# Five late slot tiles as fp32 one-hot matmuls, in place of four in three bfloat16 parts, and a weights' table built without GpSimd

### What is the reference?

```python
x = x + tanh(g_xattn) * attention(layernorm(x), ctx)     # 8 x 256 tokens, D = 128, keys through a cosine
xf = layernorm(x).reshape(2048, 128)
probs = softmax(xf @ Wg); vals, idx = top_k(probs, 2); w = vals / sum(vals)
for k in range(2):                                       # 8 experts, 256 slots each; a pick beyond them is dropped
    pos = cumsum(one_hot(idx[:, k])) - 1 + counts
    keep = pos < 256
    combine += w[:, k] * keep
for e in range(8):                                       # H = 512
    out += combine[:, e] * (gelu(xf @ W1[e] + b1[e]) @ W2[e] + b2[e])
return x + tanh(g_ffn) * out                             # all fp32
```

### Which lines change?

`LATE` goes from 4 to 5, so that 11 tiles are scattered and the late tiles belong to experts 5 (one), 6 and 7. The late rows are used as fp32, straight from `ys`, against fp32 one-hots; the split into bfloat16 parts is gone. Seven of the ten half one-hots are found by VectorE as float16 and widened by ScalarE after each expert's `weigh_b`, the other three are written by VectorE as fp32. `tile_hot` on GpSimd is gone: VectorE multiplies the weight parts into `half_hot` and then into the expert one-hot. The last `lane_hot` quads are made in smaller pieces, and the weights' matmuls stand between the two halves of expert 0's first steps.

```diff
-    LATE = 4
+    LATE = 5
+    FOUND_AHEAD = 7
+    LANE_PIECES = ((0, 2), (2, 4), (4, 6), (6, 7), (7, 8))
...
-            def slots_hot():
-                pool.wait_ge(half_hot_ready, 1)
-                pool.wait_ge(token_hot_ready, 1)
-                for u in range(ST):
-                    last = pool.tensor_tensor(by_half(tile_hot)[:, :, :, u, :], hot_of,
-                                              half_hot[:, :, u, :].unsqueeze(2).broadcast_to([P, QUADS, E, QUAD]), ALU.mult)
-                last.then_inc(tile_hot_ready, 1)
...
+            def widen(n):
+                act.wait_ge(late_found, n + 1)
...
+                act.activation(late_hot[n].rearrange("p (g q) j -> p g q j", q=QUAD),
+                               late_find[:, n % 2, :, :, :].rearrange("p g j q -> p g q j"), ACT.Copy).then_inc(late_found_hot, 1)
...
+                if 1 <= e <= FOUND_AHEAD:
+                    widen(e - 1)
...
-            keep_warm(15)
-            pe.wait_ge(weight_hot_ready, SPLIT)
-            for n in range(T * TOP_K):
...
+            keep_warm(18)
+            def weight_table(n0, n1):
+                pe.wait_ge(weight_hot_ready, SPLIT)
+                for n in range(n0, n1):
...
             def turn_up_half(h):
...
+                weight_table(h * T * TOP_K // ST, (h + 1) * T * TOP_K // ST)
...
             def add_late(e, c):
...
-            for t in range(CT):
-                    for i in tiles:
-                        for part in range(SPLIT):
-                            last = pe.matmul(late_bank[c][:, t * D:(t + 1) * D], late_hot[i][:, (c * CT + t) // QUAD, :, t % QUAD],
-                                             late_part[:, i, part, :], ...
+                pe.wait_ge(ys_ready, e + 1)
+                for i in tiles:
...
+                    for t in range(CT):
+                        n = c % (CHUNKS // 2) * CT + t
+                        last = pe.matmul(late_bank[c][:, t * D:(t + 1) * D], late_hot[2 * i + c // (CHUNKS // 2)][:, n, :],
+                                         ys[:, e, j % ST, :], ...
...
-            add_late(E - 2, 0)
-            add_late(E - 2, 1)
-            add_late(E - 1, 0)
-            add_late(E - 2, 2)
-            add_late(E - 1, 1)
-            add_late(E - 2, 3)
+            for c in range(CHUNKS):
+                for e in range(SCATTERED // ST, E - 1):
+                    add_late(e, c)
+                if c == 2:
+                    add_late(E - 1, 0)
+                    add_late(E - 1, 1)
             add_late(E - 1, 2)
             add_late(E - 1, 3)
...
+            def weigh_half(i, part):
+                dve.tensor_tensor(half_weight[:, i, :, :, :], half_hot[:, :, :, :], quads(part[:, :], ST),
+                                  ALU.mult).then_inc(half_weight_ready, 1)
+            def weigh_slots(i):
+                dve.wait_ge(half_weight_ready, i + 1)
+                for u in range(ST):
+                    last = dve.tensor_tensor(weight_hot[:, :, i, :, :].rearrange("p g (e u) q -> p g e u q", u=ST)[:, :, :, u, :],
+                                             hot_of, half_weight[:, i, :, u, :].unsqueeze(2)
+                                             .broadcast_to([P, QUADS, E, QUAD]), ALU.mult)
+                last.then_inc(weight_hot_ready, 1)
...
             for h in range(ST):
                 copy_xeT_half(h)
+            dve.wait_ge(weight_psum, 1)
+            dve.tensor_reduce(slot_weights[:, :, :], weight_ps.rearrange("p k s j -> p k j s"), AX.X,
+                              ALU.add).then_inc(slot_weights_ready, 1)
...
-                if e >= SCATTERED // ST:
-                    split_late(e)
+            for n in range(E, 2 * LATE):
+                find_late(n)
```

More of the change, by code:

```diff
@@ L158, in build @@
         lane_hot = sb("lane_hot", [P, QUADS, P, QUAD], F16)
-        tile_hot = sb("tile_hot", [P, QUADS, SLOT_TILES, QUAD], F16)
         token_hot = sb("token_hot", [P, QUADS, SLOT_TILES, QUAD], F16)
@@ L164, in build @@
         split_rest = sb("split_rest", [P, T * TOP_K])
+        half_weight = sb("half_weight", [P, SPLIT, QUADS, ST, QUAD], BF16)
         weight_hot = sb("weight_hot", [P, QUADS, SPLIT, SLOT_TILES, QUAD], BF16)
@@ L174, in build @@
         late_lane = sb("late_lane", [P, LATE, T], F16)
-        late_part = sb("late_part", [P, LATE, SPLIT, D], BF16)
-        late_rest = sb("late_rest", [P, ST, D])
+        late_find = sb("late_find", [P, 2, T // QUAD // 2, P, QUAD], F16)
         gather_at = sb("gather_at", [P, SLOT_TILES], I32)
@@ L192, in build @@
                     for half in (v[:, :, :].rearrange("p t d -> p (t d)"), khatT[:, :]) for i in range(CHUNKS // 2)]
-        late_hot = [part.rearrange("p (g j q) -> p g j q", j=P, q=QUAD) for one in (qT, yT)
-                    for part in (one[:, 0:N // 2].bitcast(BF16), one[:, N // 2:N].bitcast(BF16))]
+        flat = lambda one: one[:, :, :].rearrange("p t d -> p (t d)")
+        late_hot = [part.rearrange("p (t j) -> p t j", j=P)
+                    for part in [one[:, half * N // 2:(half + 1) * N // 2] for one in (qT, yT, flat(rows), flat(x1))
+                                 for half in range(2)]
+                    + [one[:, :, :, :].rearrange("p a h s -> p (a h s)") for one in (probs, probsT)]]
         result = x_in
@@ L232, in build @@
         weighed_b_ready, late_step, late_hot_ready = sem("weighed_b_ready"), sem("late_step"), sem("late_hot_ready")
-        part_step, late_part_ready = sem("part_step"), sem("late_part_ready")
+        late_found, late_found_hot = sem("late_found"), sem("late_found_hot")
         rows_stored, pads_stored, picks_filled = sem("rows_stored"), sem("pads_stored"), sem("picks_filled")
@@ L237, in build @@
         warm_ready, exp_top_ready = sem("warm_ready"), sem("exp_top_ready")
-        token_hot_ready, tile_hot_ready = sem("token_hot_ready"), sem("tile_hot_ready")
+        token_hot_ready, half_weight_ready = sem("token_hot_ready"), sem("half_weight_ready")
         lane_hot_ready, table_psum = sem("lane_hot_ready"), sem("table_psum")
@@ L462, in _ @@
             weights()
-            slots_hot()
             def gather(j):
@@ L599, in weigh_b @@
                 last.then_inc(weighed_b_ready, 1)
+            def widen(n):
+                act.wait_ge(late_found, n + 1)
+                if n == 4:
+                    act.wait_ge(rows_stored, 16 * 2 * len(STORE_GROUPS))
+                if n == 6:
+                    act.wait_ge(picks_filled, 16 * (T // 8 + len(STORE_GROUPS)))
+                act.activation(late_hot[n].rearrange("p (g q) j -> p g q j", q=QUAD),
+                               late_find[:, n % 2, :, :, :].rearrange("p g j q -> p g q j"), ACT.Copy).then_inc(late_found_hot, 1)
             weigh_b(0)
@@ L796, in _ @@
             last.then_inc(table_psum, 1)
-            keep_warm(15)
-            pe.wait_ge(weight_hot_ready, SPLIT)
-            for n in range(T * TOP_K):
[L800 to L803, removed]
+            keep_warm(18)
+            def weight_table(n0, n1):
+                pe.wait_ge(weight_hot_ready, SPLIT)
+                for n in range(n0, n1):
+                    last = pe.matmul(weight_ps[:, n % TOP_K, :, :], lane_hot[:, n // QUAD, :, n % QUAD],
+                                     weight_hot[:, n // QUAD, :, :, n % QUAD], start=(n == 0), stop=(n == T * TOP_K - 1))
+                if n1 == T * TOP_K:
+                    last.then_inc(weight_psum, 1)
             def turn_up_half(h):
@@ L875, in add_late @@
                 tiles = range(max(e * ST - SCATTERED, 0), (e + 1) * ST - SCATTERED)
-                if c == 0:
-                    pe.wait_ge(late_part_ready, e - SCATTERED // ST + 1)
-                    pe.wait_ge(late_hot_ready, 2 * (tiles[-1] + 1))
-                for t in range(CT):
-                    for i in tiles:
-                        for part in range(SPLIT):
-                            last = pe.matmul(late_bank[c][:, t * D:(t + 1) * D], late_hot[i][:, (c * CT + t) // QUAD, :, t % QUAD],
-                                             late_part[:, i, part, :], start=(t == 0 and i == 0 and part == 0),
-                                             stop=(t == CT - 1 and i == LATE - 1 and part == SPLIT - 1))
+                pe.wait_ge(ys_ready, e + 1)
+                for i in tiles:
+                    n = 2 * i + c // (CHUNKS // 2) + 1
+                    if n <= FOUND_AHEAD:
+                        pe.wait_ge(late_found_hot, n)
+                    else:
+                        pe.wait_ge(late_hot_ready, n - FOUND_AHEAD)
+                    j = SCATTERED + i
+                    for t in range(CT):
+                        n = c % (CHUNKS // 2) * CT + t
+                        last = pe.matmul(late_bank[c][:, t * D:(t + 1) * D], late_hot[2 * i + c // (CHUNKS // 2)][:, n, :],
+                                         ys[:, e, j % ST, :], start=(t == 0 and i == 0),
+                                         stop=(t == CT - 1 and i == LATE - 1))
```

(63 more changed lines are left out.)

### What does the profiler show before the change?

One profiled execution on the slowest core, in us unless ns is written; L12 is line 12 of the kernel. 1 busy time (PEld: TensorE's weight loads), 2 busy tenths in 40 slices (PEclk: granted clock), 3 DMA queues, 4 the chain that ended last, 5 costly groups with the idle time before them and its releaser, 6 DMA issues.

```text
span 110.5 us, 2350 instructions
## 1 busy us (share of the span) xinstructions
PE 98.1 (89%) x789; PEld 78.1 (71%) x789; DVE 71.5 (65%) x273; ACT 54.5 (49%) x136; POOL 71.8 (65%) x116
## 2 busy tenths in 40 slices
PE   4499999989999898999789779999999999999940
PEld 1148775548788887883346559989988987999940
DVE  0058999945878687999987238554653737533860
ACT  0464777997696994677000253763583484100000
POOL 7996997995498976546617777777777777200000
PEclk9999999999999999999999999999999999999998
DMA  2999999999100529056601333333311112159836
GB/s 57 207 322 350 370 330 330 325 332 327 33 3 3 190 90 295 4 185 191 191 6 47 95 95 104 119 98 107 101 47 47 47 47 71 30 141 388 316 113 190
DMA packets 20893, 17.53 MB, mean 159 GB/s; under 512 B 1233, under 2 KB 18002, under 8 KB 20882
## 3 DMA queue, kind: packets, MB, share of 16 engines
q1 hardware_dynamic: 19154, 14.05, 40.9%
q0 software_dynamic: 1152, 2.89, 8.6%
q10 hardware_dynamic: 576, 0.46, 1.8%
HBM read 11.36 MB, written 6.03 MB: 157 GB/s over the span
## 4 chain that ended last, share of the span: by engine, by line
PE 42%; DVE 15%; DMA 14%; POOL 10%; issue 7%; ACT 7%; SPq 1%; POOLq 1%; DVEq 0%; ACTq 0%
PE bank L859 9%; DMA khatT<-picks 7%; PE bank L840 6%; POOL picks L480 5%; DMA keys_in<-in_keys 4%; PE bank L634 4%; PE bank L697 3%; PE bank L655 3%; PE bank L640 3%; DMA picks<-ys,scatter_at 3%; DVE lane_hot L1081 3%; PE bank L686 2%; ACT probs L542 2%; DVE shared L918 2%; DVE x L957 2%
## 5 line engine op out<-in xcount | busy, mean ns | idle before, releaser
L466 POOL DMA_INDIRECT shared<-tokens,gather_at x16 | 15.9, 994 | 7.1 <-issue 4.6
L607 ACT ACTIVATE hid<-bank,keys_in 128x256 f32<-128x256 f32 x32 | 13.1, 470 | 14.2 <-PE bank L840 12.2
L859 PE MATMUL bank<-w,hid 128*128 128x128 f32 x128 | 16.2, 280 | 0.6 <-ACT hid L607 0.6
L859 PEld LDWEIGHTS bank<-w,hid 128*128 128x128 f32 x128 | 14.9, 191 | 2.3 <-issue 2.2
L480 POOL DMA_INDIRECT picks<-ys,scatter_at x12 | 12.4, 1033 | 3.7 <-issue 3.4
L840 PE MATMUL bank<-xeT,w 128*128 128x256 f32 x56 | 13.2, 379 | 0.0
L655 PE MATMUL bank<-warm_up,ones 128*128 128x512 f16 x41 | 11.6, 414 | 1.5 <-POOL warm_up L342 1.5
L840 PEld LDWEIGHTS bank<-xeT,w 128*128 128x128 f32 x56 | 10.1, 190 | 1.1
L597 ACT ACTIVATE weighed_b<-b_all,slot_weight 128x128 f32<-128x128 f32 x16 | 5.5, 399 | 9.7 <-DVE slot_weight L1140 9.7
L1152 DVE COPY xeT<-bank 128x256 f32<-128x256 f32 x7 | 3.0, 424 | 9.2 <-PE bank L830 9.2
L697 PE MATMUL bank<-v,probsT 128*128 128x128 f32 x64 | 8.5, 276 | 0.3 <-DVE x L957 0.3
(11 more groups left out here) (155 smaller groups left out, 219.3 us busy)
## 6 DMA issues: line engine op xcount, KB each, us to landing
w<-in_W SPq DMA_DIRECT2D x4, 512.0 KB, 7.7
w<-in_W SPq DMA_DIRECT2D x8, 256.0 KB, 7.3
x_in<-in_x SPq DMA_DIRECT2D x4, 256.0 KB, 6.7
picks<-zeros SPq DMA_DIRECT2D x2, 512.0 KB, 6.9
tokens<-x SPq DMA_DIRECT2D x2, 512.0 KB, 3.2
tokens<-rows SPq DMA_DIRECT2D x2, 512.0 KB, 3.1
picks<-x SPq DMA_DIRECT2D x2, 512.0 KB, 4.6
v<-picks SPq DMA_DIRECT2D x2, 512.0 KB, 4.1
```

The source lines that it names most:

```text
L466: pool.indirect_dma_start(out=xe[:, j, :], out_offset=None, in_=tokens[:, :], in_offset=bass.IndirectOffsetOnAxis(ap=gather_at[:, j:j + 1] ...
L607: last = act.activation(hid[:, e % 2, c, :], up_bank[e % 2][c // 2][:, c % 2 * CAPACITY:(c % 2 + 1) * CAPACITY], ACT.Gelu_apprx_tanh, bias ...
L859: last = pe.matmul(down_bank[e % 2][:, h * D:(h + 1) * D], hid[:, e % 2, c, h * P:(h + 1) * P], w2[:, e, c, :], start=(h == 0 and c == 0), ...
```

### How long did it take before?

| what | value |
|---|---|
| median of three runs (lowest to highest) | 113.35 us (112.36 to 113.97) |
| the profiled execution, and its span | 112.58 us, 110.5 us |
| busy share of TensorE, VectorE, ScalarE, GpSimd | 89%, 65%, 49%, 65% |
| first gather starts; last gather starts | 58.16 us; 77.67 us |
| `weighed_b` of expert 0 starts (ScalarE) | 62.23 us, two in 0.69 us |
| `hid` of expert 0 starts (ScalarE) | 64.85 us |
| last two scatters start | 92.18 us, 93.45 us |
| first load of `picks` issued; fourth chunk's add starts | 96.90 us; 105.58 us |
| granted clock of TensorE, mean | 0.997 |

### What did the forecast say?

TensorE was taken to end last: late adds 7.9 us longer, less 0.75 us of earlier start and about 0.5 us at the last sum, move the end by about 6.6 us, to 120.0 us; range 117.8 to 121.6.

### Did it help?

The kernel now needs 5.9% more time.

The change makes the kernel slower: 119.12 us median (118.71 to 119.38) against 112.92 us for the kernel before in the same comparison, a ratio of 1.059 with a 95% interval of 1.054 to 1.063. The ratio compares fast runs alone, so it is larger than the ratio of these two medians (1.055). The profiled execution took 118.71 us with a span of 117.0 us, 6.5 us more than the span before.

The account below looks back on a forecast made before the run.

Parts of the forecast that it names:

- The price of an fp32 matmul: In TensorE's late adds after the last expert: 0.232 us each as in down, 80 matmuls 18.6 us, 7.9 us more.
- The picks: At the kernel's end: one scatter less, at 1.27 us, brings them some 2.4 us earlier, so their path no longer ends last.
- The experts' pace: In the expert loop: TensorE sets the pace, which stays as it was; widening fits into ScalarE's waits.
- The early gain: Before the experts: token table and first gather about 1.2 us earlier, of which expert 0 gets about 0.75 us.
- The other side: In the late adds: fp32 at one record each, 0.116 us, 9.3 us in all, kernel about 110.8 us; chance of faster 0.05.

### Why was the prediction right?

The kernel is slower because TensorE, which ends last, does the late adds (the one-hot matmuls behind the last expert, for the slot tiles that aren't scattered) in 80 fp32 matmuls that take 17.88 us, where 192 bfloat16 matmuls take 10.73 us (measured with the former late adds put back into the changed kernel). This is 7.15 us more. The late adds start 0.19 us earlier, and the last chunk's sum, no longer queued behind the third's, comes 0.39 us sooner behind them. The sum is 6.57 us, and the spans of the two profiled executions differ by 6.5 us. TensorE's granted clock was 1.00 of 2.4 GHz during the late adds of both, so the clock has no part in it.

- **The price of an fp32 matmul.** The forecast took it from the experts' `down` matmuls, of the same shape and type, at 0.232 us each. Measured are 0.2235 us, 17.9 us in place of 18.6 us for 80. The step held; the term was 0.7 us too large, because the first of the 16 records of a `down` takes 0.18 us to the next start and the others 0.11 us, and a long run of late adds keeps the shorter pace. One fp32 matmul is four times a bfloat16 one (0.2235 against 0.0559 us), so it costs more than the three bfloat16 parts it replaces (0.168 us). The Trainium skill, FP8 and Floating Point Precision, section TensorE Precision Notes, says that true FP32 takes 4 passes through the array; the trace agrees, with a ratio of 4.0.
- **Both halves of the late change cost.** With the changed early part kept, four tiles in bfloat16 parts took 0.997 of the time before, five tiles 1.021, four tiles in fp32 1.031, and with five in fp32, the whole change, it is 1.059. In the late stage alone the type costs 3.6 us with four tiles, and the fifth tile another 3.6 us in fp32.
- **The order of the adds** isn't the cause: with it kept and the rows in bfloat16 parts, the span was 4.7 us shorter.
- **The picks.** The forecast had them come about 2.4 us earlier, off the path. Their load was issued 4.06 us earlier, and VectorE waited for TensorE's banks for 10.1 us. The path held and the size didn't: the last scatter started 2.89 us earlier (90.56 against 93.45 us), and from its start to the load it was 2.28 us in place of 3.45 us.
- **The experts' pace.** The forecast kept it, with ScalarE's widening of the one-hots in waits that are there anyway. An expert takes 3.97 us in both kernels, and ScalarE's wait for `up` fell from 1.75 us to 0.71 us. The step held.
- **The early gain was mis-sized.** The forecast had the first gather 1.2 us earlier and gave 0.75 us of it to the experts, so 0.45 us to the weights' table, which now lies behind the gathered halves. The gather came 1.32 us earlier and the experts 0.19 us; 0.11 us of both was there before any changed code ran, so the change itself gave 1.21 us and left 0.08 us. The weights' table took 1.13 us and not 0.45 us. The larger piece is the wait for its result: ScalarE computes weighed_b ahead of the first hid, and hid started 1.59 us behind the second `up` half in place of 0.75 us. A smaller piece is weight_hot: VectorE's six operations read the expert one-hot in steps of eight elements and took about 0.5 us each, 3.2 us in all, where three operations took 1.10 us before. With the one-hot copied into steps of one beforehand the experts started 0.37 us earlier, and the wait for weighed_b stayed.
- **Two misses cancel, by luck.** The late stage was 0.7 us shorter and the early gain 0.56 us smaller than forecast, so the total is nearer than its terms. The time itself, 119.12 us against 120.0 us, is 0.9 us off, about half of it because the forecast started from 113.35 us, the median of three runs, and the kernel before took 112.92 us in the comparison.
- **The other side**, a faster kernel, would have needed fp32 adds at one record each, 9.3 us. TensorE's timeline shows two records for each, 0.112 us apart.

### What carries over to other kernels?

Price a change of type on TensorE by the pace of a group of the same type and shape in the same trace, start to start, and count records against the matmuls in the code: here fp32 had two records for each, at twice the length. Work that is taken off a path which ties with another gives only what the other path leaves; here a scatter of 1.27 us was traded for 3.6 us of TensorE's time on the engine that ends last. When an operation moves from one engine to another, read the step of its operands too, not the number of elements alone, and follow its result to the engine that has it next in order: here ScalarE's first hid stood some 0.8 us longer behind the weights.

### What was not expected of the hardware?

- A VectorE product of 256 16-bit elements came every 0.50 us with one operand read in steps of eight elements, and every 0.20 us with all operands in steps of one (four operations in 2.09 us and in 0.89 us). The Trainium skill, VectorE: DVE Perf Modes, section Mode 2×_1P, says that the packed mode needs 16-bit types and a step of one, and yields two results a cycle; the trace agrees that the step decides, though the difference here is 2.5 times.
- GpSimd's second gather took 1.21 us while those strided operations ran beside it, and 0.94 us with the other layout, whose operations ended just as it began. In the kernel before, a lane_hot operation of VectorE rose from 0.69 us to as much as 1.26 us while GpSimd had a product beside it. In both pairs one engine was slower while the other worked; the cause wasn't isolated.
